# Block weights of the last network: made once and reloaded per image, in an eight-core FFT-and-convolution kernel

**Trace summary.** How to read it: one execution, slowest core, us unless ns; L and a number is a source line. 1 busy time by engine, 2 the same in 40 slices (tenths; PEclk the granted TensorE clock), 3 DMA queues, 4 the chain that set the end, 5 groups by cost and what they waited for, 6 DMA issues and landing times.

```text
span 2062.5 us, 66100 instructions; the slowest of 8 cores (2042.5 to 2062.5 us)
## 1 busy us (share of the span) xinstructions
PE 1963.5 (95%) x30756; PEld 790.3 (38%) x30756; DVE 929.1 (45%) x1287; ACT 1362.1 (66%) x1325; POOL 48.4 (2%) x55
## 2 busy tenths in 40 slices
PE   4799999999989999999999999999899999999998
PEld 1355542222245553222225555222223555522222
DVE  6777741222467772122256775122136677511111
ACT  1244459999644437999955442999893544399997
POOL 6100000000000000000000000000000000000000
PEclk9899999999999999999999999999999999999999
DMA  8211111221131110131032111013104111100000
GB/s 208 76 27 27 27 32 40 63 50 18 34 102 27 27 32 11 45 69 30 18 77 59 27 27 33 24 42 72 19 14 105 31 27 27 33 1 17 11 17 11
DMA packets 63547, 84.48 MB, mean 41 GB/s; under 512 B 10816, under 2 KB 59936, under 8 KB 61088
## 3 DMA queue, kind: packets, MB, share of 16 engines
q1 hardware_dynamic: 59097, 74.27, 16.1%
q10 hardware_dynamic: 4175, 5.98, 1.1%
HBM read 63.36 MB, written 16.85 MB: 39 GB/s over the span
## 4 chain that ended last, share of the span: by engine, by line
PE 87%; ACT 4%; DVE 4%; DMA 2%; DVEq 1%; issue 1%; ACTq 0%; another core or an unknown queue 0%; SPq 0%
PE PS L757 26%; PE PS L768 22%; PE PS L694 9%; PE PS L702 8%; PE PS L647 8%; PE PS L525 4%; PE PS L585 4%; PE PS L609 2%; PE PS L535 1%; DMA hmem<-x_d 1%; ACT hmem L843 1%; PE PS L625 1%; ACT work L850 1%; ACT hmem L835 1%; DMA x_d<-work 1%
## 5 line engine op out<-in xcount | busy, mean ns | idle before, releaser
L850 ACT ACTIVATE work<-PS 128x512 f32<-128x512 f32 x608 | 575.6, 1030 | 42.2 <-PE PS L757 42.0
L757 PE MATMUL PS<-hmem,single 32*128 32x512 f32 x4096 | 567.7, 638 | 13.3 <-ACT gst L850 5.6
L757 PEld LDWEIGHTS PS<-hmem,single 32*128 32x128 f32 x4096 | 167.8, 183 | 412.8 <-ACT work L850 115.0
L768 PE MATMUL PS<-work,f2w 128*32 128x512 f32 x2432 | 297.4, 599 | 0.0
L843 ACT ACTIVATE hmem<-PS 128x2048 f32<-128x2048 f32 x132 | 248.1, 1879 | 61.7 <-PE PS L702 43.7
L1212 DVE SCALAR_TENSOR_TENSOR work<-PS,work 128x512 f32<-128x512 f32 x132 | 91.3, 692 | 397.9 <-PE PS L768 397.9
L1124 DVE STREAM_TRANSPOSE work<-hmem 128x2048 f32<-128x2048 f32 x108 | 239.1, 2277 | 50.2 <-ACT hmem L843 50.0
L850 ACT ACTIVATE gst<-PS 128x512 f32<-128x512 f32 (+1 forms) x256 | 249.6, 1040 | 0.0
L821 ACT ACTIVATE gst<-PS 128x264 f32<-128x264 f32 x80 | 29.2, 423 | 303.7 <-PE PS L625 196.0
L702 PE MATMUL PS<-late,gst 24*128 24x256 f32 x2816 | 190.1, 405 | 0.0
L702 PEld LDWEIGHTS PS<-late,gst 24*128 24x128 f32 x2816 | 134.4, 189 | 98.6 <-issue 76.3
(11 more groups left out here) (142 smaller groups left out, 1424.9 us busy)
## 6 DMA issues: line engine op xcount, KB each, us to landing
work<-in_x SPq DMA_DIRECT2D x161, 128.0 KB, 2.5
wspec<-in_spec_w SPq DMA_DIRECT2D x96, 90.0 KB, 2.2
hmem<-x_d SPq DMA_DIRECT2D x16, 528.0 KB
x_d<-work SPq DMA_DIRECT2D x64, 128.0 KB, 3.8
wspec<-in_spec_w SPq DMA_DIRECT2D x96, 60.0 KB, 2.1
work<-x_d SPq DMA_DIRECT2D x48, 64.0 KB
wspec<-x_d SPq DMA_DIRECT2D x48, 64.0 KB
out_x<-work SPq DMA_DIRECT2D x48, 64.0 KB
```

What stands on the lines that cost most here:

```text
L757: mm = nc.tensor.matmul(PS[:, fc_bank(p, r), :], block_w[32 * r:32 * r + 32, k, g, :], unit(u)[32 * r:32 * r + 32, g, :], start=True, stop ...
L768: mm = nc.tensor.matmul(PS[32 * c:32 * c + 32, bank, :], f2w[:, k, g, :], act(p)[:, c, :], start=first, stop=not first, tile_position=(0, ...
L850: nc.scalar.activation(act(p)[:, strips, :], PS[:, bank:bank + (3 if rest else 1), :], ACT.Silu).then_inc(s_silu, 1)
```

**Old kernel.**

| | value |
|---|---|
| time, median of 3 | 2057.56 us (2054.48 to 2200.25) |
| profiled execution, its own time | 2064.34 us |
| its span, slowest of 8 cores | 2062.5 us (cores: 2042.5 to 2062.5) |
| TensorE matmuls, busy | 1963.5 us, 95% |
| ScalarE, busy | 1362.1 us, 66% |
| VectorE, busy | 929.1 us, 45% |
| chain that ended last | TensorE 87%, ScalarE 4%, VectorE 4%, DMA 2% |
| granted TensorE clock, by core | 0.980 to 0.990 of full speed |

**Task.**

```python
h = fc0(concat(x, grid))                       # 4 groups, 10 channels each
for i in range(4):
    h1 = _spectral_conv(h, sp_w1[i], sp_w2[i])     # 24 x 12 Fourier modes
    h2 = _gconv1x1(h, w_w[i], w_b[i])
    h = h1 + h2
    if i < 3:
        h = _gswish(h, betas[i])
h = _gswish(_gconv1x1(h, fc1_w, fc1_b), betas[3])  # 10 -> 128 channels in each of 4 groups
return _gconv1x1(h, fc2_w, fc2_b)
```

**Change tried.** VectorE makes the three variants once, in the first image, right after its copies of layer 0's inverse rows and before the first turn of that layer. It reads the scaled fc1 weights from the setup area in `hmem` (GpSimd now scales them in place there), so ScalarE waits for the variants before it overwrites that area with unit 4. SyncE stores the variants (128 x 1536 f32) in DRAM, and VectorE waits for that store before the tenth turn of the first image's layer 0, which overwrites `single`. In each image SyncE loads them back into `single` once the modes of layer 3 are mixed, and TensorE waits for that load ahead of the network.

```diff
@@ -195,6 +195,7 @@
 
         x1_d = nc.dram_tensor("x1_d", [C, XROWS, W], F32, kind="Internal")
         scr_d = nc.dram_tensor("scr_d", [2048], F32, kind="Internal")
+        blockw_d = nc.dram_tensor("blockw_d", [128, NBLK * FCW1], F32, kind="Internal")
 
 
 
@@ -246,7 +247,7 @@
         sp, rsp, fscale, bias_scale = (sb(n, [128, BETAS]) for n in ("sp", "rsp", "fscale", "bias_scale"))
         spt = fscale
         biasn = sb("biasn", [128, LAYERS, CH // 2, 2]); fsc = sb("fsc", [128, 2, 3, WID])
-        f1w = sb("f1w", [128, G, FF]); f2w = sb("f2w", [128, NBLK, G, 32])
+        f2w = sb("f2w", [128, NBLK, G, 32])
         single = sb("single", [128, 2048])
         singles = [part.rearrange("p (s x y k) -> p s y x k", s=4, x=8, y=2)
                    for part in (work[:, 16384:18432], single[:, :])]
@@ -265,7 +266,7 @@
         s_w = sem("setup_inputs_loaded"); s_set = sem("setup_vector"); s_sact = sem("setup_scalar")
         s_set0 = sem("setup_products"); s_early = sem("conv_tables_loaded"); s_late = sem("tables_loaded")
         s_fcraw = sem("fc_weights_raw"); s_clear = sem("cleared");
-        s_blockw = sem("fc_weights_of_blocks"); s_modes = sem("first_modes_weights"); s_fcw = sem("fc_weights_scaled")
+        s_blockw = sem("fc_weights_of_blocks_loaded"); s_blocks = sem("fc_weights_of_blocks"); s_blockst = sem("fc_weights_of_blocks_stored"); s_modes = sem("first_modes_weights"); s_fcw = sem("fc2_weights_scaled"); s_f1w = sem("fc1_weights_scaled")
         s_x = [sem(f"x_quarter{n}_loaded") for n in range(4)]; s_stin = sem("stats_in"); s_stps = sem("stats_summed"); s_var = sem("variance")
         s_rstd = sem("rstd"); s_z = sem("z_ready")
         s_cop = [sem(f"conv_operand{n}_loaded") for n in range(2)]; s_lp = sem("lift_factors"); s_lnorm = sem("lift_normalised")
@@ -407,6 +408,9 @@
                         lift(u // 2 - 2)
                 lift(2)
                 lift(3)
+                if i == 0:
+                    sp_.wait_ge(s_blocks, 1)
+                    sp_.dma_start(blockw_d[:, :], single[:, 0:NBLK * FCW1]).then_inc(s_blockst, 16)
                 sp_.wait_ge(s_out, i * OUT + HEAD_OUT)
                 for l in range(1, LAYERS):
                     sp_.wait_ge(s_ot, i * 4 + l)
@@ -445,6 +449,8 @@
                                               ).then_inc(s_out, 16)
 
                 sp_.wait_ge(s_ot, i * 4 + 4)
+                sp_.wait_ge(s_blockst, 16)
+                sp_.dma_start(single[:, 0:NBLK * FCW1], blockw_d[:, :]).then_inc(s_blockw, 16)
                 residual(0)
                 residual(1)
 
@@ -770,7 +776,8 @@
                                               start=first, stop=not first, tile_position=(0, 32 * c))
                     return mm
 
-                pe.wait_ge(s_blockw, i + 1)
+                pe.wait_ge(s_fcw, 1)
+                pe.wait_ge(s_blockw, (i + 1) * 16)
                 pe.wait_ge(s_hrow, (i + 1) * (4 * PU) - 1)
                 pe.wait_ge(s_hlast, (i + 1) * PU - 1)
                 for m in range(BATCHES + 1):
@@ -837,6 +844,8 @@
                 for lay in range(LAYERS):
                     inverse_kept(i, lay)
                     for u in range(PU):
+                        if (i, lay, u) == (0, 0, 4):
+                            act_.wait_ge(s_blocks, 1)
                         act_.wait_ge(s_row, i * (4 * PU) + (lay * PU + u + 1))
                         at = pixel_bank(lay, u)
                         if lay < LAYERS - 1:
@@ -1119,6 +1128,8 @@
 
 
             def turn(i, lay, u):
+                if (i, lay, u) == (0, 0, UNITS + 1):
+                    dve.wait_ge(s_blockst, 16)
                 dve.wait_ge(s_hrow, i * (4 * PU) + (lay * PU + u + 1))
                 to = pairs[u // 2][:, :, 2 * (u % 2):2 * (u % 2) + 2] if u < UNITS else singles[u - UNITS]
                 V.transpose(to, unit(u)).then_inc(s_tr, 1)
@@ -1154,15 +1165,14 @@
                 dve.wait_ge(s_sum, done + WID)
 
 
-            def weights_of_blocks(i):
-                if i == 0:
-                    dve.wait_ge(s_fcw, 1)
+            def weights_of_blocks():
+                dve.wait_ge(s_f1w, 1)
                 for k in range(NBLK):
-                    V.stream_shuffle(block_w[:, k], f1w[:, :, :], [min(q // NBLK, WID - 1) for q in range(30)] + [30, 31])
+                    V.stream_shuffle(block_w[:, k], raw_f1, [min(q // NBLK, WID - 1) for q in range(30)] + [30, 31])
                 V.drain()
                 for k in range(NBLK):
                     V.tensor_scalar(block_w[:, k], block_w[:, k], inside[:, 8 + k:9 + k], None, ALU.mult)
-                V.drain().then_inc(s_blockw, 1)
+                V.drain().then_inc(s_blocks, 1)
 
             x_stats(0, 0, CHUNKS)
             x_mean()
@@ -1185,6 +1195,8 @@
                 dve.wait_ge(s_sum, i * PR + SC)
                 mixed(0, 6)
                 inverse_kept(i, 0)
+                if i == 0:
+                    weights_of_blocks()
                 for lay in range(LAYERS - 1):
                     for u in range(PU):
                         turn(i, lay, u)
@@ -1199,8 +1211,6 @@
                     dve.wait_ge(s_row, i * (4 * PU) + (3 * PU + u + 1))
                     at = pixel_bank(LAYERS - 1, u)
                     V.tensor_copy(unit(u)[:, 2:4], PS[:, at + 2:at + 4, :]).then_inc(s_hlast, 1)
-                    if u == 1:
-                        weights_of_blocks(i)
                 for m in range(1, BATCHES + 1):
                     u, nth = divmod(m - 1, BLOCKS // 2)
                     q = sum(u >= b for _, b in PIECES)
@@ -1269,7 +1279,7 @@
                 nc.gpsimd.drain()
             pool.wait_ge(s_set, SETUP_V)
             gate = lambda a, l: a[:, LAYERS + G * l:LAYERS + G * l + G]
-            nc.gpsimd.tensor_tensor(f1w[:, :, :], raw_f1, gate(sp, 3).unsqueeze(2).to_broadcast([128, G, FF]), ALU.mult)
+            nc.gpsimd.tensor_tensor(raw_f1, raw_f1, gate(sp, 3).unsqueeze(2).to_broadcast([128, G, FF]), ALU.mult).then_inc(s_f1w, 1)
             spread_of(0)
             pool.wait_ge(s_wsp, 16)
             times_spectrum(setup_acc, 0)
```

**Estimate beforehand.** TensorE, busy 95% of the span, was taken to bound the last layer's pixel stage and the whole kernel. Four waits of 1.9 us, 7.7 us, off 2057.6 gave 2049.9 us; expected 2050 us, range 2044 to 2057.

**After the run.** The edit hardly moved the run time (-0.45%).

| | before | after |
|---|---|---|
| time, median | 2063.38 us (21 runs) | 2055.6 us (21 runs) |
| ratio | | 0.9955, 95% interval 0.9938 to 0.9972 |
| span of the slowest core, profiled execution | 2062.5 us | 2042.3 us |
| spans of the cores, profiled execution | 2042.5 to 2062.5 us | 2031.4 to 2042.3 us |
| granted TensorE clock by core, same execution | 0.980 to 0.990 | 0.989 to 0.994 |

The time fell by 0.45%, 9 us (6 to 13 by the interval). The medians take in executions in which one die ran at a lower clock; the ratio leaves those out.

The account below looks back on a forecast made before the run.

Parts of the forecast that it names:

- Six instructions are removed from a stage that TensorE bounds; two units take 4.22 us in place of 6.14: Last layer's pixel stage: without six VectorE instructions (3.5 us in the first image), TensorE no longer loses 1.9 us per image.
- The same loss in each of four images: Last layer's pixel stage: TensorE loses 1.9 us in every image; the table of waits shows 7.3 us in four waits.
- It all lies on TensorE's path and is not taken up later: After the pixel-stage wait: nothing behind it waits for a fixed time, so 4 x 1.9 = 7.7 us come off the end.
- What is added is hidden: Layer 0, first image: 3.5 us of weights fit 5.57 us idle; store about 4 of 22 us; reload about 27 us ahead.
- The way to a slower kernel: Store landing after 131.4 us, or reload delaying residual loads, costs TensorE over 1.9 us per image: about 2062 us; no separate chance.
- The sum has the wait as its only term: Whole kernel: the gain is TensorE's wait for VectorE's copy alone, 4 x 1.9 = 7.7 us.
- The time: Whole kernel: 2050 us expected, 2044 to 2057, faster by 0.4%; chance 0.98 of staying within 2%.

**Why the prediction was right, and what it left out.**

The main cause is the one that was predicted: while VectorE made the weights, TensorE waited 1.9 us for a copy, in each of four images. The table of TensorE's waits has 7.3 us for it before and no such row after; it is a little less than 4 x 1.9 us because in the first image part of the delay shows as a shorter wait (1.47 us on core 5). Putting the same six instructions back alone, with everything else as changed, took the whole gain away (0.9997 of the time before). Spreading them so that none delays a copy, with no other change to the kernel before, gave 0.9969. Making the weights twice lengthened the waits by 14.5 us and the time by 15 (12 to 18).

Point by point:

- *Six instructions are removed from a stage that TensorE bounds; two units take 4.22 us in place of 6.14.* Right where nothing else disturbs; after, two units take 4.22 us in the same place, and the whole pixel stage of layer 3 takes 23.1 us in place of 25.1 with the wait alone. The sum was 4 x 1.9 = 7.7 us. Measured by the ratio: 9 us, with 6 to 13 in the interval. The mean span of all cores, which scatters less than the slowest core's, fell from 2051.4 us (20 executions) to 2043.8 us (16 executions, not timed side by side with those), by 7.6 us, and to 2044.1 us where the work was only spread.
- *The same loss in each of four images.* Not quite. In the first image of the profiled executions the stage went from 25.2 to 24.5 us only, as a mean of the cores. TensorE has a pause of its own there, 1.4 to 1.7 us on three cores after; before, it stood inside the wait or in its place, and the change uncovered it.
- *It all lies on TensorE's path and is not taken up later.* Right: with the weights made twice the waits grew by 14.5 us and the time by 15.
- *What is added is hidden.* Right as far as the trace shows it: the weights fit into an idle time of VectorE with 1.73 us to spare, the store landed in 3.9 us where about 4 had been estimated and 21 were free, the reload is issued 29 us ahead of its first reader, and the mode weights of layer 1 are issued 6 us later than before (108.6 and 102.5 us) where 7 had been expected. The way to a slower kernel, a late store or residuals held back, did not occur; no wait for either is in the trace. With the reload doubled the kernel took 0.9978 of the time before (0.9948 to 1.0008), and its cores took 4 us more on average than those of the kernel after (2048.1 and 2043.8 us). Its trace has pauses of TensorE of 2.1 to 4.3 us in the first image, on five cores, that no other trace has at that place. So a reload that its reader never waits for may still cost time; for the single reload no cost was shown.
- *The sum has the wait as its only term.* This was incomplete: it had no term for the clock. Behind the waits of images 1 to 3 the granted clock fell to 1.2 GHz in 15 of 24 cases before. Where it was low for 3.4 us, the pixel stage of layer 3 took 26.7 us, and where it was low for 6.8 us, 28.1 to 28.2, against 25.1 with the wait alone and 23.1 without the wait. Over the four images of that execution the falls cost 4.6 us per core. The Trainium skill, "TensorE: Matmul & The Clock Gate", section "HAM oscillation — how this bites in real kernels", describes waits, there for DMA, that slow the next matmuls as well by letting the clock fall; the trace agrees, with a group that takes 3.66 us behind the wait and 2.01 else. In the profiled executions wait and clock together made the stage 10.5 us shorter over four images (104.9 to 94.4 us, means of the cores). The timed 7.6 to 9 us do not tell the clock's share apart, so that the sum without it came so near is in part luck.
- *The time.* 2050 us, 2044 to 2057, was counted from a median of three runs, 2057.56. Over 21 runs the kernel before has 2063.38, so 2055.6 after is nearer to the upper end than the gain alone would put it. That the base was 5.8 us too low was absorbed by the width of the range.

Why did the two profiled executions differ by 20 us? On average over the cores they differ by 18.8 us (2054.8 and 2036.0), and three things in the traces make up about 18.5 of it. The first is the 10.5 us of the stage just told, and it alone can be put down to the change. The second is a lower clock elsewhere: in the execution before, cores 4 and 5 have 14 stretches of 4.7 to 6.7 us at a granted clock of 0.81, 79.7 us in all, and cores 6 and 7 have 6 such stretches, 31.2 us. None of the other five traces has one. Three stretches of core 5 that hold 3.6, 2.6 and 3.5 us of such a low clock; the clock printed (the third number from the end) is the mean of the stretch:

```profile
133.00:139.00 6.00, 6.00 (x187) 4.20 (x172) 2.78 (x2) 0.06 (x1) 0.00 (x0) 0.89 0.01 3
185.00:190.00 5.00, 5.00 (x167) 3.54 (x163) 2.63 (x2) 0.00 (x0) 0.00 (x0) 0.90 0.01 3
239.00:245.00 6.00, 6.00 (x192) 4.21 (x188) 2.56 (x2) 0.00 (x0) 0.00 (x0) 0.89 0.02 5
```

TensorE was busy throughout these. If a fifth of that time was lost (0.19 x 79.7 and 0.19 x 31.2 us, an estimate), it is 5.2 us per core, and 15 us on core 5, the slowest. The third is ScalarE's: at 1478 us core 5 before has a pause of ScalarE that made TensorE wait 5.62 us; six of eight cores before show such a wait of 3.0 to 5.6 us there, and only two after, of 1.6 and 2.4 us, which makes 2.8 us per core. ScalarE (two rows) and TensorE, kernel before, core 5, timeline:

```profile
1477.52 0.60 ACT L850 ACTIVATE hmem<-PS 128x512 f32<-128x512 f32 x1
...
1484.25 1.45 ACT L850 ACTIVATE hmem<-PS 128x1536 f32<-128x1536 f32 x1 [6.13 <-remote]
...
1486.24 3.65 PE L757 MATMUL PS<-hmem,single 32*128 32x512 f32 x16 [5.62 <-ACT gst L850]
```

The change doesn't touch the stages of the second and the third, and the timed runs show 9 us, not 20. With 2044.11 us the profiled execution after was also the fastest of its 21. So about half of the difference between the two profiles is scatter between executions, and not the change's merit. What causes ScalarE's pause was not tried.

**What to carry to other kernels.**

Count what an engine off the critical path costs by the wait that it causes on the bounding engine, not by its busy time: 3.5 us of VectorE in one piece made TensorE wait 1.9 us per image, the same work in six pieces of 0.5 to 0.7 us not at all, and 7 us in one piece 5.4. Before moving such work to another place through memory, try to spread it over the idle gaps where it stands: moving the six instructions apart gave much the same gain as the DRAM copy with its semaphores. A transfer that no reader waits for is not yet shown to be free: with the reload made twice the cores took 4 us more on average. And compare small gains over many runs, since one pair of profiles showed twice the gain.

**What the hardware showed that was not expected.**

- TensorE's clock fell to half behind waits of 1.9 us, and not always: behind 15 of 24 waits of 1.96 us in the kernel before, behind 7 of 32 waits of 1.4 to 1.9 us with the wait put back, behind 32 of 32 where the wait was 5.4 us. A fall added 1.6 or 3.1 us to the 1.9 us of the wait itself.
- TensorE and ScalarE have single pauses of 1.3 to 6.3 us that no engine and no data transfer of the kernel explains; the profile calls them "issue" or "remote". Those of TensorE go with the fetching of its instructions. From 120 us on, the six traces have 61 such pauses of over 1.3 us on TensorE, and every one ended 1.26 to 1.72 us after a packet of 16 KB on queue 8, of the kind "instruction", had landed. With the reload made twice, core 1 stopped at 281.7 us, the packet ran from 283.04 to 284.55, and TensorE went on at 285.97. The residual loads were under way there until 285 us. The pause with the work spread, at 1266.6 us on core 5, stands at the end of these loads too. That they hold the fetch back is likely, and was not tested. The Trainium skill, "Runtime: NRT & Kernel Launch", section "Instruction fetch mechanics", says that the engines' instructions are fetched in blocks by DMA, mostly hidden; the traces agree on the blocks, and here 61 fetches were not hidden.
- Some of the pauses keep their place from one program to the next, and some do not. One of 1.4 us stands in the first image's layer 3 both before (at 269.3 us on core 0) and after (at 269.4 us on core 3). ScalarE's stand between 1467 and 1485 us in five of the six traces, on one to six cores. Those of 2.2 to 5.5 us in image 2's layer 3 are there with the wait put back, with the work spread and with the reload doubled, and neither before nor after.

```profile
268.31 1.10 PE L700 MATMUL PS<-hmem,mix 30*32 30x512 f32 x21
270.85 2.17 PE L700 MATMUL PS<-hmem,mix 30*32 30x512 f32 x43 [1.44 <-issue]
```

That is TensorE of core 3 in the kernel after, image 0: the pause stands almost where the removed wait stood, and on three cores (1.4 to 1.7 us) it ate most of that image's 1.9 us. In the kernel before it stood behind the same 21 matmuls of a group.
